# Attention in an adaLN block: V kept in SBUF, the causal mask added on VectorE, loads reordered, and the loop over batches unrolled

## The diff under test

- V stays in SBUF (`keep["v"]`, 32 KB on each partition). ScalarE writes it there in the projection; GpSimd copies a group's part into the tile beside the ones. The stores and loads of V are gone.
- The mask products on TensorE are gone. Where a product touches the diagonal, VectorE's reduction becomes a `tensor_tensor_reduce`, which adds an fp32 mask from SBUF, scales by -1 and takes the minimum; it also writes the sum as bf16 to a tile that nobody reads.
- The maxima rows of the first group are stored after the loads of groups 0 and 1, no longer after those of all four.
- `groups` writes out all 16 groups on every engine.

```diff
         loads = [...]
-        FILLS = 13
+        FILLS = 11
...
+            nc.gpsimd.affine_select(out=keep["mask"][:, BLK - P:], in_=keep["mask"][:, BLK - P:], pattern=[[-1, P]], compare_op=ALU.is_ge,
                                     fill=MASKED, base=0, channel_multiplier=1).then_inc(filled, 1)
...
-                    for n in range(NB):
-                        sp.wait_ge(s["v_ready"], 4 * (j - 1) + n + 1)
-                        sp.dma_start(dram["v"][bass.ds(pb, 1), :, :, pu * NB + n, :].rearrange("a g p c -> p (a g) c"),
-                                     va[n][:].rearrange("p (g h) c -> p g (h c)", g=G)).then_inc(v_stored[n], 16)
...
+                    pb, pu = b - 1 + u, 1 - u
                     for n in range(NB):
                         act.wait_ge(s["v_done"], 4 * (j - 1) + n + 1)
-                        if not early:
-                            act.wait_ge(v_stored[n], 16 * (j - 1))
-                        nc.scalar.activation(va[n][:, :, 0:DH], ps[:, V + n, 0:D].rearrange("p (h d) -> p h d", h=H),
-                                             ACT.Copy).then_inc(s["v_ready"], 1)
+                        nc.scalar.activation(keep["v"][:, bass.ds(pb, 1), pu * NB + n, :].rearrange("p a c -> p (a c)"),
+                                             ps[:, V + n, 0:D], ACT.Copy).then_inc(s["v_ready"], 1)
...
-            with eng.Fori(0, B - 1) as b:
-                for g in range(G):
-                    body(b, g, True, True)
-            for g in range(G):
-                body(B - 1, g, g < G - 1, g < G - 2)
+            for i in range(G * B):
+                body(i // G, i % G, i < G * B - 1, i < G * B - 2)
...
-                sp.dma_start(vs[g][:], dram["v"][bass.ds(b, 1), g].rearrange("a p k c -> (a p) k c")).then_inc(m_loaded[g], 16)
...
-            for g in range(NG):
+            for g in range(2):
                 load(g, 0)
             store_maxima(0, FIRST_TURN // MXB + 1)
+            for g in range(2, NG):
+                load(g, 0)
...
-                on_diagonal = k0 + n == (qt + 1) * P
-                ins = nc.tensor.matmul(ps[:, MX + v, 0:n], qs[g][0:PRODUCTS * DH, head, qt * P:(qt + 1) * P],
-                                       ks[g][0:PRODUCTS * DH, head, k0:k0 + n], start=True, stop=not on_diagonal)
-                if on_diagonal:
-                    ins = nc.tensor.matmul(ps[:, MX + v, n - P:n], keep["identb"][:], keep["mask"][:], start=False, stop=True)
-                ins.then_inc(s_done[v], 1)
+                nc.tensor.matmul(ps[:, MX + v, 0:n], qs[g][0:PRODUCTS * DH, head, qt * P:(qt + 1) * P],
+                                 ks[g][0:PRODUCTS * DH, head, k0:k0 + n], start=True, stop=True).then_inc(s_done[v], 1)
...
                 for s in DIAG:
                     cut(i, s)
-
+                    if s == DIAG[0] and (g == 0 or b < B - 1):
+                        pl.wait_ge(pv_done[1], FREE + NU // 2 * i)
+                        take_v((g - 1) % G, b if g == 0 else b + 1)
+
+            def take_v(g, b):
+
+                hold(pl, held)
+                nc.gpsimd.tensor_copy(vs[g][:, :, :, 0:DH], keep["v"][:, bass.ds(b, 1), :, g * HPG * DH:(g + 1) * HPG * DH].rearrange(
+                    "p a k (h d) -> p (a k) h d", h=HPG)).then_inc(vs_ready, 1)
...
-                nc.vector.tensor_reduce(out, ps[:, MX + v, 0:n], AX.X, ALU.max, negate=True).then_inc(s_used[v], 1)
+                if k0 + n == (qt + 1) * P:
+                    hold(dve, held)
+                    nc.vector.tensor_tensor_reduce(masked[v][:, 0:n], ps[:, MX + v, 0:n], keep["mask"][:, BLK - n:], -1.0, -MASKED,
+                                                   ALU.add, ALU.min, out).then_inc(s_used[v], 1)
+                else:
+                    nc.vector.tensor_reduce(out, ps[:, MX + v, 0:n], AX.X, ALU.max, negate=True).then_inc(s_used[v], 1)
```

More of the change, by code:

```diff
@@ L146, in _ @@
             nc.gpsimd.memset(keep["ident"][:], 0.0).then_inc(filled, 1)
-            nc.gpsimd.memset(keep["identb"][:], 0.0).then_inc(filled, 1)
             nc.gpsimd.memset(keep["mask"][:], 0.0).then_inc(filled, 1)
@@ L150, in _ @@
             nc.gpsimd.memset(keep["ones"][:], 1.0).then_inc(filled, 1)
[L151 to L156, removed]
+            pl.wait_ge(filled, 5)
+            nc.gpsimd.affine_select(out=keep["ident"][:], in_=keep["ident"][:], pattern=[[-1, P]], compare_op=ALU.not_equal,
+                                    fill=1.0, base=0, channel_multiplier=1).then_inc(filled, 1)
+            nc.gpsimd.affine_select(out=keep["mask"][:, BLK - P:], in_=keep["mask"][:, BLK - P:], pattern=[[-1, P]], compare_op=ALU.is_ge,
                                     fill=MASKED, base=0, channel_multiplier=1).then_inc(filled, 1)
@@ L228, in project @@
         rest = [pool.sb(f"rest{n}", [P, BLK], F32) for n in range(4)]
-        va = [pool.sb(f"va{n}", [P, H, 2 * DH], F32) for n in range(NB)]
         shift = pool.sb("shift", [P, 2, KC], F32)
@@ L237, in project @@
         names = ("stats_ready", "mv_ready", "var_ready", "std_ready", "rstd_ready", "xhat_ready", "xt_done", "shift_ready", "ht_ready",
-                 "qk_done", "high_ready", "rest_ready", "mid_ready", "low_ready", "v_done", "v_ready", "ones_ready", "held",
+                 "qk_done", "high_ready", "rest_ready", "mid_ready", "low_ready", "v_done", "v_ready", "held",
                  "rows_done", "rows_copied", "gate_step", "rows_ready", "rows_stored")
         s = {n: pool.sem(n) for n in names}
-        x_loaded, qk_stored, v_stored = pool.sems("x_loaded"), pool.sems("qk_stored", 4), pool.sems("v_stored", NB)
+        x_loaded, qk_stored = pool.sems("x_loaded"), pool.sems("qk_stored", 4)
         block = ctx.enter_context(nc.Block())
@@ L278, in _ @@
                 sp.wait_ge(qk_stored[n], 16 * 2 * B)
-            for n in range(NB):
-                sp.wait_ge(v_stored[n], 16 * 2 * B)
         @block.tensor
@@ L364, in step @@
                     take_mid(3)
+                    pb, pu = b - 1 + u, 1 - u
                     for n in range(NB):
                         act.wait_ge(s["v_done"], 4 * (j - 1) + n + 1)
-                        if not early:
-                            act.wait_ge(v_stored[n], 16 * (j - 1))
-                        nc.scalar.activation(va[n][:, :, 0:DH], ps[:, V + n, 0:D].rearrange("p (h d) -> p h d", h=H),
-                                             ACT.Copy).then_inc(s["v_ready"], 1)
+                        nc.scalar.activation(keep["v"][:, bass.ds(pb, 1), pu * NB + n, :].rearrange("p a c -> p (a c)"),
+                                             ps[:, V + n, 0:D], ACT.Copy).then_inc(s["v_ready"], 1)
             deviation(0)
-            act.wait_ge(s["ones_ready"], NB)
             blocks(act, step)
@@ L385, in step @@
                         nc.gpsimd.tensor_tensor(low[n], rest[n][:], mid[n], ALU.subtract).then_inc(s["low_ready"], 1)
-            for n in range(NB):
-                nc.gpsimd.memset(va[n][:, :, DH:], 1.0).then_inc(s["ones_ready"], 1)
             blocks(pl, step)
@@ L473, in attend @@
         ks = [pool.sb(f"ks{u}", [P, HPG, S], BF16) for u in range(NG)]
-        vs = [pool.sb(f"vs{u}", [P, KT, P], F32) for u in range(NG)]
+        vs = [pool.sb(f"vs{u}", [P, KT, HPG, 2 * DH], F32) for u in range(NG)]
         prob = [pool.sb(f"prob{w}", [P, HPG, 2 * BANK], F32) for w in range(2)]
@@ L480, in attend @@
         out_sb = [pool.sb(f"out_sb{w}", [P, BLK], F32) for w in range(2)]
+        masked = [pool.sb(f"masked{v}", [P, BLK], BF16) for v in range(3)]
         ps = pool.ps()
@@ L488, in attend @@
         pv_done, o_used, o_stored = pool.sems("pv_done"), pool.sem("o_used"), pool.sems("o_stored")
-        ones_ready, held = pool.sem("ones_ready"), pool.sem("held")
+        ones_ready, vs_ready, held = pool.sem("ones_ready"), pool.sem("vs_ready"), pool.sem("held")
         block = ctx.enter_context(nc.Block())
@@ L578, in body @@
                 store_out(g, b, 1)
-                if not isinstance(b, int):
+                if b < B - 1:
                     sp.wait_ge(pv_done[1], FREE + NU // 2 * (i + 1))
@@ L617, in weigh @@
                         pe.wait_ge(o_used, FREE + 2 * i + qb)
+                        pe.wait_ge(vs_ready, NG + i + 1)
                 kt, col = keys[half]
@@ L621, in weigh @@
                     ins = nc.tensor.matmul(ps[32 * head:32 * head + 32, O, q0 - qb * BLK:BLK],
-                                           vs[g][:, kt, 32 * head:32 * head + 32], prob[s % 2][:, head, col:col + n],
+                                           vs[g][:, kt, head], prob[s % 2][:, head, col:col + n],
                                            start=kt == 0, stop=kt == (qb + 1) * NB - 1, skip_group_check=True)
@@ L632, in step @@
                 if c == 0:
-                    pe.wait_ge(m_loaded[g], 48 * (b + 1))
+                    pe.wait_ge(m_loaded[g], 32 * (b + 1))
                 if c == AHEAD and more:
@@ L657, in body @@
                     step(b, g, c, nxt, more)
```

(17 more changed lines are left out.)

## The computation

```python
h = _layernorm(x, axis=-1) * (1 + ca) + sa
q, k, v = (h @ w.T).reshape(B, S, H, Dh).transpose(0, 2, 1, 3)   # for wq, wk, wv
scores = jnp.einsum('bhqd,bhkd->bhqk', q, k) / jnp.sqrt(jnp.float32(Dh))
scores = jnp.where(causal, scores, -jnp.inf)
attn = jax.nn.softmax(scores, axis=-1)
out = jnp.einsum('bhqk,bhkd->bhqd', attn, v)
x = x + ga * (out.transpose(0, 2, 1, 3).reshape(B, S, H * Dh) @ wo.T)
# then layernorm, router, top 2 of 8 experts, and a second gated residual
```

## Baseline

| | |
|---|---|
| median of 3 runs | 1238.21 us (1236.33 to 1241.02) |
| profiled execution | 1240.81 us, span 1238.2 us |
| busy share of the span | TensorE 85%, VectorE 65%, ScalarE 44%, GpSimd 37% |
| projection | from about 33 to 119 us |
| attention | from 140.5 us (its first product) to about 650 us |
| granted TensorE clock, 150 to 165 us | 0.50 |
| granted clock, 165 to 195 us | 0.66 |
| granted clock, 195 to 250 us and 445 to 640 us | 1.00 |
| V tiles to DRAM | 32 transfers of 256 KB |
| V tiles from DRAM | 16 transfers of 512 KB |

### Profiler output for the unedited kernel

The page is one execution under the profiler, slowest core; times in us unless marked ns, Lnnn a source line. Parts: engine busy times, 40 slices in busy tenths (PEclk is TensorE's granted clock), DMA queues, the critical chain, the costliest instruction groups (busy, mean ns, idle before and its releaser), DMA issues. The chain is left out here.

```text
span 1238.2 us, 23450 instructions
## 1 busy us (share of the span) xinstructions
PE 1051.5 (85%) x6538; PEld 643.7 (52%) x6539; DVE 799.8 (65%) x1955; ACT 540.9 (44%) x866; POOL 458.4 (37%) x569
## 2 busy tenths in 40 slices
PE   4998469998999899999993677830899999999995
PEld 2555124343344334444421455630688888888885
DVE  3664468886788778888821588778655555555553
ACT  1565006665566666666681122224433333333331
POOL 1344402221122112222222178773255555555554
PEclk8999559999999999999996777555899999999998
DMA  4687980444444444444003657642244444444443
GB/s 153 218 274 248 150 131 7 80 83 80 75 78 81 80 77 78 82 80 79 11 15 112 208 206 250 235 152 79 39 80 81 80 81 81 80 81 81 77 83 54
DMA packets 103393, 133.09 MB, mean 107 GB/s; under 512 B 13993, under 2 KB 77614, under 8 KB 102162
## 3 DMA queue, kind: packets, MB, share of 16 engines
q1 hardware_dynamic: 86610, 105.01, 35.7%
q0 software_dynamic: 16704, 27.08, 12.0%
HBM read 82.79 MB, written 48.99 MB: 106 GB/s over the span
## 5 line engine op out<-in xcount | busy, mean ns | idle before, releaser
L687 ACT ACTIVATE att_prob<-att_ps 128x384 f32<-128x384 f32 (+2 forms) x384 | 298.7, 812 | 217.9 <-PE att_ps L645 217.7
L745 DVE TENSOR_REDUCE att_negmax<-att_ps 128x1 f32<-128x512 f32 (+3 forms) x512 | 293.2, 587 | 113.8 <-PE att_ps L595 68.3
L595 PE MATMUL att_ps<-att_ks,att_qs 96*128 96x512 bf16 (+3 forms) x768 | 257.8, 348 | 47.7 <-DMA att_ks<-k_parts 21.8
L726 POOL TENSOR_SCALAR_AFFINE_SELECT att_prob<-att_prob 128x256 f32<-128x256 f32 x256 | 103.9, 406 | 412.6 <-ACT att_prob L687 412.3
L645 PE MATMUL att_ps<-att_qs,att_ks 98*128 98x512 bf16 (+3 forms) x768 | 244.5, 330 | 1.8 <-ACT att_prob L687 1.3
L595 PEld LDWEIGHTS att_ps<-att_ks,att_qs 96*128 96x128 bf16 x768 | 76.3, 99 | 226.3 <-issue 117.2
L621 PE MATMUL att_ps<-att_prob,att_vs 128*32 128x512 f32 (+3 forms) x1536 | 165.2, 503 | 1.8 <-POOL att_prob L726 1.7
L1374 POOL DMA_INDIRECT exp_gb<-batch_gates,exp_batch x71 | 69.6, 980 | 171.3 <-DVE exp_y L1391 98.8
L1365 POOL DMA_INDIRECT out<-exp_y,exp_token x71 | 112.9, 1590 | 28.3 <-issue 21.1
L745 DVE TENSOR_REDUCE att_negmax_far<-att_ps 128x1 f32<-128x128 f32 (+3 forms) x256 | 122.8, 480 | 0.1
L1285 PE MATMUL exp_ps<-wuh,exp_xth 128*128 x284 | 119.7, 422 | 1.1 <-DVE exp_xtl L1396 1.1
(11 more groups left out here) (168 smaller groups left out, 1562.8 us busy)
## 6 DMA issues: line engine op xcount, KB each, us to landing
att_qs<-q_parts SPq DMA_DIRECT2D x96, 128.0 KB, 4.6
att_ks<-k_parts SPq DMA_DIRECT2D x96, 128.0 KB, 7.5
exp_x<-x_by_expert SPq DMA_DIRECT2D x71, 129.0 KB, 2.1
v_tiles<-prj_va SPq DMA_DIRECT2D x32, 256.0 KB, 3.5
att_vs<-v_tiles SPq DMA_DIRECT2D x16, 512.0 KB, 9.4
wu<-in_wu SPq DMA_DIRECT2D x8, 1024.0 KB, 7.0
q_parts<-prj_parts SPq DMA_DIRECT2D x16, 384.0 KB, 2.6
k_parts<-prj_parts SPq DMA_DIRECT2D x16, 384.0 KB, 2.7
```

Source lines behind the costliest of these rows:

```text
L595: ins = nc.tensor.matmul(ps[:, MX + v, 0:n], qs[g][0:PRODUCTS * DH, head, qt * P:(qt + 1) * P], ks[g][0:PRODUCTS * DH, head, k0:k0 + n], s ...
L687: nc.scalar.activation(prob[s % 2][:, head, 0:n], ps[:, ST + 2 * (c % 2):ST + 2 * (c % 2) + 2, :].rearrange("p a n -> p (a n)")[:, 0:n], A ...
L726: nc.gpsimd.affine_select(out=both, in_=both, pattern=[[0, 2], [1, P]], compare_op=ALU.is_ge, fill=0.0, base=0, channel_multiplier=-1).the ...
L745: nc.vector.tensor_reduce(out, ps[:, MX + v, 0:n], AX.X, ALU.max, negate=True).then_inc(s_used[v], 1)
```

## Expected

TensorE was taken to set the pace, with VectorE close behind. Gains of 21 (masks) + 12 (loop) + 8 (load order) + 2 (hand-over) = 43 us off 1238 gave 1195 us, range 1168 to 1243.

## On the chip

The kernel now needs 2.9% less time.

The kernel after takes 1201.86 us (median of 4 runs, 1199.37 to 1203.50); the kernel before, with one more run beside it, 1237.66 us. The ratio is 0.9705, 95% interval 0.9679 to 0.9731: 36.5 us off (33.3 to 39.7).

The account below looks back on a forecast made before the run.

Parts of the forecast that it names:

- TensorE sets the pace and VectorE stands close behind: Steady part of attention: TensorE busy 64.39 of 65 us, VectorE 54.42; a group takes 29.0 us, VectorE works 24.3.
- The 32 mask products cost TensorE 1.6 to 2.4 us of a group: Attention on TensorE: each removed mask product was estimated at 0.05 us, up to 0.075 with dispatch, at full clock.
- VectorE pays 50 ns more for each masked reduction, so 1.3 us of a group and 21 us in all are gained: Masks moved to 32 VectorE reductions add 1.6 us of its work per group; net gain 1.3 us, 21 in 16 groups.
- The loop's turns cost 12 us: Between batches in attention: two turns seemed to lose 7 us each; straight code was taken to gain 12 us.
- The first maxima rows would come 8 us sooner: Start of attention: rows no longer queue behind loads of groups 2 and 3; 8 us taken of a 10.2 us wait.
- V in SBUF gives 2 us more at the hand-over from the projection to attention: Hand-over to attention: without V's stores and loads it may gain 2 us; V's copies fit GpSimd's idle time.
- The way to a slower kernel, 1269 us: Masked reductions on VectorE cost 250 ns more, not 50: 32.3 us per group, 53 us lost against 22 gained; slower 0.14.

## Review

### Why the prediction was right, and where its terms were off

The forecast was 43 us off, 1195 us, within 1168 to 1243; the time fell by 36.5 us, to 1201.86. The direction and the range held. In the profiled executions the gain is 39.1 us. Its main causes are three: **15.0 us from the shorter group, 13.5 us from the two turns of the loop, and 10.5 us from the first maxima rows that no longer queue behind loads.** The first two are shown by undoing one part alone: with the mask products back on TensorE all 15.0 us came back, and with the loop back 16.3. The third has two parts of the change behind it, V's removal and the new order. No run undid both. TensorE's wait for these rows went from 10.2 us to none; it was 3.6 us with the old order alone put back, and none with V's traffic alone put back.

- **TensorE sets the pace and VectorE stands close behind (right).** With the reductions halved and no mask products, a group takes 27.21 us. The kernel after takes 28.25, so TensorE now loses 1.04 us of each group to VectorE, which returns the three PSUM banks. 27.21 and 1.9 for the masks make 29.1, so in the kernel before (29.35) it lost only some 0.2.
- **The 32 mask products cost TensorE 1.6 to 2.4 us of a group (right).** At full clock the next product starts 0.06 us after a mask product:

```profile
329.90 0.22 PE L598 MATMUL att_ps<-mask,identb 128*128 128x128 bf16 x1
329.96 0.33 PE L645 MATMUL att_ps<-att_qs,att_ks 98*128 98x384 bf16 x1
```

  These two rows are of the kernel before; the modelled duration of 0.22 us, by which the 512 mask products looked like 117 us of work on its page, is not their price. 32 x 0.06 = 1.9 us per group were taken off TensorE. With the masks put back alone, the group went from 28.25 back to the 29.35 us of before.
- **VectorE pays 50 ns more for each masked reduction, so 1.3 us of a group and 21 us in all are gained (the term that was mis-sized).** The forecast read 686 ns for a plain reduction and 687 for a two-operand instruction of the same size, 1 ns apart, and put 50 ns without a row for it. A steady group pays 7 ns for each: with plain reductions in the place of the 32 masked ones it took 28.03 us instead of 28.25. Only at the start of attention, where VectorE sets the pace, was it more: a head, with eight of them, took 5.96 us there and 5.73 with plain ones, 28 ns for each, some of it in waits for TensorE. The readout of the accumulator has a record of 83 ns of its own, but the following operation starts with it. The Trainium skill, "VectorE: DVE Perf Modes", section "Two Vector instructions with no wait between them", states that an operation which also writes out its accumulator is two instructions; the trace agrees, with the two records. The group gained 1.10 us. By these numbers that is the 1.9 us of the masks, less about 0.8 that TensorE now waits more for VectorE (1.04 less the 0.2 of before), 0.22 of it for the fused form. So the reason given for losing part of the 1.9 was mostly wrong: VectorE got hardly slower, it was already near the limit, and was uncovered. Counted from one group's maxima to the next there are 15 gaps. The 14 behind the first make 15.0 us and not 21. The first took 28.91 us and, with the masks back on TensorE, 28.96, so it gained nothing by the masks, and VectorE bounds the start of attention (14.5 of 15 us busy before).
- **The loop's turns cost 12 us (right in kind, 13.5 measured).** The two gaps that held a turn were 7.3 and 6.2 us longer than the rest. With the loop alone put back, each was 8 us longer and the time rose by 1.06% of before. What the forecast did not see is the make-up: at the first turn TensorE stood 2.8 us at its own and 1.5 us for VectorE, which had stalled for 2.0 us at its turn, 6 us earlier. Behind these gaps the granted clock was 0.50 for some 6 us, which cost 3.4 more. At the second turn the two stands were 3.1 and 1.3 us and the clock, 0.73 and 0.71 for 6 us, cost 1.7. The stands of TensorE and VectorE at their own turns are marked "issue": the profile shows nothing that they waited for. Packets of an instruction queue (q8) do fall there: one within 0.7 us of the start of TensorE's stand and one within 0.7 us of its end, 3 us apart, at both turns, where straight code has at least 13 us between two in attention. The Trainium skill, "Runtime: NRT & Kernel Launch", section "Instruction fetch mechanics", states that prefetch is sequential and that a taken branch to a target outside the two pages that are held must fetch it first. The stands and the crowded packets at the turns fit that. A packet is through in under 0.2 us, so what fills the rest of a stand stays open.
- **The first maxima rows would come 8 us sooner (too low, 10.5 measured), by the new order (only half of the reason).** The forecast took 8 of a wait of 10.2 us; the whole of it went. The rows took 13.3 us from issue to landing behind 8 MB of loads. With V gone and the old order kept TensorE waited 3.6 us, not 10.2; with V back and the new order the wait was gone. Either part of the change removes most of it.
- **V in SBUF gives 2 us more at the hand-over from the projection to attention (seen in the traces, too small for the time).** The first product of attention waited 18.1 to 19.5 us for K without V's traffic and 21.8 to 22.1 with it, so the place was right. It came at 140.5 us before and at 139.0 after, and at 140.6 with V sent through DRAM again and all else kept; the other executions without V's traffic have 136.6 to 138.2, so the size is uncertain. The time with V through DRAM was 0.9684 of before against 0.9705, no slower, with intervals of some 3 us. V's traffic was off the path in the steady part, and so were the copies on GpSimd that took its place: groups stayed at 28.25 us.
- **The way to a slower kernel, 1269 us, was a fused operation that costs VectorE 250 ns more (did not come true):** it cost 7 ns in a steady group.

36.5 us measured stand below the sum of 43. The group's term was 6 us too high, and the first group's maxima were done only 1.25 us earlier where the hand-over was to give 2, while loop and rows together brought 4 more than said. 1.2 us were lost behind the last group. That makes the 39.1 us of the profiled executions; the rest is their difference to the medians. So the total came near in part because the terms that were too low made up for most of the group's.

### What to carry to other kernels

Price a small matmul by the distance to the start of the next one, not by its duration in the table, and then ask which engine stands behind TensorE. Here 1.9 us were taken off a group and 1.1 came through, because VectorE became the limit before all of it was gained. When every engine runs a loop of its own, a turn can stall each at another moment, as it did here, with TensorE's lower clock on top; look for windows with fewer matmuls and a clock below 1.00. Issue a small transfer on the critical path ahead of the bulk loads of its queue. Leaving bytes out of the queue and reordering it are two cures for one wait, and their gains do not add.

### What the runs showed of the hardware that was not expected

- A masked reduction as one VectorE instruction (add a mask from SBUF, scale, minimum, bf16 output) over 512 fp32 columns from PSUM takes 683 ns against 689 for the plain reduction and starts its follower after the same 0.61 us. The readout record of 83 ns overlaps the next operation. In the full kernel the price was 7 ns in a steady group and, with some waits for TensorE, 28 ns at the start of attention, where VectorE sets the pace.
- After a standstill of TensorE (busy 0.51 of 3 us) its clock was granted at 0.50 for about 6 us, although it was back at work. At this turn that cost more (3.4 us) than the standstill at its own turn, 2.8 us. At the other turn, after 0.12 busy of 3 us, it was 0.73 and 0.71 for 6 us, 1.7 us lost. With the loop put back into the new kernel the clock was down to 0.50 by 287 us, when TensorE had waited 1.96 us for VectorE (busy 1.04 of 3 us) and had yet to come to its own stand.
- At each turn of the loop two 16 KB packets of an instruction queue were 3 to 4 us apart, where straight code had at least 13 us between two.
- Groups inside the loop took 28.35 us and the same groups in straight code 28.25. In the kernel before both were 29.35. Why is open.
